# Attention over a graph on eight cores: one small step moves from VectorE to ScalarE, and one wait of TensorE is split

## The edit

Two things change. The weights of the third pair (`make_weights(LAST - 1)`) are made by ScalarE in two steps, between its cut of the last z of that pair and the first exponential of the next, and no longer by VectorE in one step between the reciprocal and the low part of that z. And the high products of z wait for x's high part; the wait for its low part comes later, ahead of the first product that reads it, once a pair.

```diff
@@ stage_z_high, TensorE
             claim(f, 0)
-            pe.wait_ge(xn_lo_ready, p + 1)
+            pe.wait_ge(xn_hi_ready, p + 1)
             pe.wait_ge(p_hi_ready, tile_no(i, h) + 1)
             for at, t in enumerate(halves_of(f)):
                 if at:
                     claim(f, 1)
                 for a in range(2):
+                    if a and not at and i % CP == h == 0:
+                        pe.wait_ge(xn_lo_ready, p + 1)
                     for s in range(ST):
                         z_product(i, h, t, a, 0, s, start=a == s == 0, stop=False)
@@ ScalarE's program
         cut_xn(LAST)
         cut_z(i, 1)
+        make_weights(LAST - 1)
         high_p(BY_DVE, 0)
@@ VectorE's program
         gather_sums(LAST - 1)
         invert_sums(LAST - 1)
-        make_weights(LAST - 1)
         cut_z(i, 1)
         shift(BY_DVE, 0)
```

## The program it belongs to

```python
# x: 2048 x 256, adj: 2048 x 2048, Wq, Wk, Wv: 256 x 2048, Wout: 2048 x 256, 8 heads
q, k, v = ((x @ W).reshape(8, 2048, 256) for W in (Wq, Wk, Wv))
a = einsum('hnd,hmd->hnm', q, k) * 256 ** -0.5 + adj + adj
a = where(adj == 0, -1000000.0, a)
a = where(adj == 0, 0.0, softmax(a, axis=-1))
o = einsum('hnm,hmd->hnd', a, v).transpose(1, 0, 2).reshape(2048, 2048)
out = layernorm(x + o @ Wout)          # eps 1e-5, no affine part
```

## Where the time went without the edit

| | |
|---|---|
| time of the kernel | median 412.5 us of 3 runs (391.79 to 439.71) |
| profiled execution | 391.71 us; span of its slowest core 389.9 us |
| granted clock, either die | 0.996 |
| TensorE (PE) busy | 380.7 us, 98% of the span |
| VectorE (DVE) / GpSimd (POOL) / ScalarE (ACT) busy | 276.9 / 185.3 / 164.1 us |
| chain that ended last | PE 94%, DVE 2%, DMA 2%, issue 1% |
| TensorE's waits by releaser | ident at the start 1.9, keymax 0.8, p_hi (line 690) at the start 0.5, z_lo 0.2 us |

### Its profile

One profiled execution on the slowest core, in us unless ns is written; L12 is line 12 of the kernel. 1 busy time (PEld: TensorE's weight loads), 2 busy tenths in 40 slices (PEclk: granted clock), 3 DMA queues, 4 the chain that ended last, 5 costly groups with the idle time before them and its releaser, 6 DMA issues.

```text
span 389.9 us, 5752 instructions; the slowest of 8 cores (388.3 to 389.9 us)
## 1 busy us (share of the span) xinstructions
PE 380.7 (98%) x1728; PEld 315.8 (81%) x1728; DVE 276.9 (71%) x363; ACT 164.1 (42%) x192; POOL 185.3 (48%) x113
## 2 busy tenths in 40 slices
PE   7999999999999999999999999999999999999994
PEld 7878888888888888888888888888888887778883
DVE  2889877689687488855747398774728598798664
ACT  4552442363533423653341712835170613577521
POOL 0378852469544516664452704757180702248410
PEclk9999999999999999999999999999999999999998
DMA  7766200010000001020000001021000000001000
GB/s 205 237 205 181 91 0 3 0 54 2 1 0 2 0 2 55 2 81 27 2 0 2 1 0 56 1 83 27 0 2 0 0 2 1 28 1 29 0 0 29
DMA packets 5213, 13.74 MB, mean 35 GB/s; under 512 B 576, under 2 KB 1344, under 8 KB 5184
## 3 DMA queue, kind: packets, MB, share of 16 engines
q1 hardware_dynamic: 4896, 13.11, 11.0%
q10 hardware_dynamic: 288, 0.26, 0.2%
HBM read 13.11 MB, written 0.26 MB: 34 GB/s over the span
## 4 chain that ended last, share of the span: by engine, by line
PE 94%; DVE 2%; DMA 2%; issue 1%; SPq 0%; ACT 0%; DVEq 0%; ACTq 0%
PE ps_ring L465 23%; PE ps_ring L439 22%; PE ps_o L494 21%; PE ps_ring L417 15%; PE ps_ring L429 7%; PE ps_o L558 2%; PE ps_ring L359 2%; DMA logits<-wk_second 2%; PE ps_ring L558 1%; PE ps_o L359 0%; PE ps_ring L398 0%; DVE keymax L1147 0%; DVE z_lo L1215 0%; DVE acc L1297 0%; DVE logits L1131 0%
## 5 line engine op out<-in xcount | busy, mean ns | idle before, releaser
L972 POOL TENSOR_TENSOR logits<-logits,maxes 128x1024 f32<-128x1024 f32 x23 | 54.9, 2410 | 82.4 <-DVE keymax L1147 55.4
L783 ACT ACTIVATE z_hi<-ps_ring 128x1024 fp32r<-128x1024 f32 (+1 forms) x35 | 29.2, 854 | 101.8 <-PE ps_ring L465 101.8
L1115 DVE TENSOR_TENSOR qk_lo<-ps_ring,qk_hi 128x1024 fp32r<-128x1024 f32 (+1 forms) x34 | 34.6, 1031 | 42.5 <-ACT qk_hi L752 42.5
L752 ACT ACTIVATE qk_hi<-ps_ring 128x1024 fp32r<-128x1024 f32 (+1 forms) x34 | 29.0, 870 | 44.5 <-PE ps_ring L429 44.5
L1215 DVE TENSOR_TENSOR z_lo<-ps_ring,z_hi 128x1024 fp32r<-128x1024 f32 (+1 forms) x35 | 34.7, 1008 | 18.1 <-ACT z_hi L783 18.1
L1207 DVE TENSOR_TENSOR p_lo<-logits,p_hi 128x1024 fp32r<-128x1024 f32 x32 | 43.2, 1372 | 4.0 <-ACT logits L773 4.0
L1131 DVE TENSOR_TENSOR logits<-ps_ring,bias 128x1024 f32<-128x1024 f32 (+1 forms) x39 | 39.5, 1028 | 7.0 <-PE ps_ring L439 6.5
L1147 DVE TENSOR_TENSOR keymax<-keymax,logits 128x512 f32<-128x512 f32 x48 | 36.0, 750 | 6.5 <-DVE logits L1131 4.0
L768 ACT ACTIVATE p_hi<-logits 128x1024 fp32r<-128x1024 f32 x32 | 33.8, 1055 | 14.2 <-DVE logits L1202 11.9
L465 PE MATMUL ps_ring<-p_hi,xa_hi 128*128 128x512 f32 x128 | 39.7, 391 | 0.0
L465 PE MATMUL ps_ring<-p_hi,xa_lo 128*128 128x512 f32 x128 | 39.5, 389 | 0.0
(11 more groups left out here) (184 smaller groups left out, 711.8 us busy)
## 6 DMA issues: line engine op xcount, KB each, us to landing
bias<-adj_t SPq DMA_DIRECT2D x4, 512.0 KB, 8.1
wo_raw<-wout SPq DMA_DIRECT2D x8, 256.0 KB, 4.6
logits<-wv SPq DMA_DIRECT2D x4, 512.0 KB, 4.6
staging<-x_n SPq DMA_DIRECT2D x4, 512.0 KB, 5.0
logits<-wk_t SPq DMA_DIRECT2D x3, 512.0 KB, 10.0
staging<-x_t SPq DMA_DIRECT2D x3, 512.0 KB, 4.2
staging<-x_first SPq DMA_DIRECT2D x2, 256.0 KB, 6.7
wo_raw<-wq_t ACTq DMA_DIRECT2D x2, 128.0 KB, 3.3
```

What stands on the lines that cost most here:

```text
L972: pool.tensor_tensor(tile, tile, maxes[:, h, :].unsqueeze(1).to_broadcast([P, WIDE // R, R]), ALU.subtract).then_inc(shifted, 1)
L1115: done = dve.tensor_tensor(lo, ps[:, banks, :].rearrange("p t (h r) -> p t h r", h=2), hi, ALU.subtract)
```

## Measured

The edit saved 0.59% of the run time.

| | before | after |
|---|---|---|
| median of all runs | 392.24 us (7 runs, lowest 391.32) | 389.61 us (7 runs, lowest 389.24) |
| ratio of the compared runs | | 0.9941, 95% interval 0.9913 to 0.9969 |
| span of the slowest core, profiled | 389.9 us | 388.0 us |

By the ratio the kernel is faster by 0.6%, or 2.3 us of 392; the forecast was 390.3 us. Runs in which the cores of a die had a lower granted clock (412 to 440 us, before and after) are left out of the ratio.

The account below looks back on a forecast made before the run. The prediction took TensorE to bound the kernel, busy for 380.7 of 389.9 us. From 391.7 us it took off 1.4 us for the last turn and nothing for the split wait: 390.3 us, range 388.8 to 393.0.

Parts of the forecast that it names:

- loses about 1.6 us at the last turn: At keymax's transposes and z_lo, TensorE loses about 1.6 us in all and gets back some 1.4 us.
- The weights are held behind GpSimd's cut of x's low part: At the turn to the last pair, VectorE's third-pair weights take 1.59 us, against 0.163 us at the kernel's end.
- both read two operands from SBUF: At the last turn, the claimed condition for VectorE's 1.59 us weights instruction being held behind GpSimd's cut.
- z_lo, the step behind the weights: At the last turn, z_lo starts at 326.0 in place of 327.43 and runs its usual 1.23 us, not held.
- ScalarE pays nothing for the weights: Before the exponential, two ScalarE steps of 0.28 us fit in 4.05 us of idle and cost nothing.
- The rival: ScalarE waits for the reciprocal before the exponentials and delays z's products: about 1 us, 392.7 us; no separate chance given.
- Waiting for x's high part alone frees nothing: At z's high products, no xa_lo waits are listed; xa_lo is ready at 327.5, six microseconds before use: no gain.
- The sum: For the whole kernel, 391.7 us less the last turn's 1.4 us gives 390.3 us.

## Review

### Why the prediction was right, and where it was not

The main cause of the measured gain is that a tiny VectorE instruction was held behind a GpSimd instruction at a place where TensorE waited for VectorE's next steps. With the weights alone moved to ScalarE TensorE's stretch from its first o product at the last turn to its first product of the last y fell from 54.46 to 53.00 us, and the kernel took 0.9964 of its time. With the weights left on VectorE and only GpSimd's cut of x started after them, the instruction fell from 1.59 to 0.17 us, that stretch to 53.08 us, the time to 0.9967. Of the 2.12 us that the traces of the whole change show, 1.45 come from this turn.

1. *TensorE bounds the kernel and loses about 1.6 us at the last turn, of which 1.4 us come back.* Right: 1.45 us came back. The loss itself was a little larger: its weight loads idled 1.15 us ahead of the transposes of keymax and 0.61 us at z_lo, 1.76 us in all. Afterwards 0.21 us and nothing were left.

2. *The weights are held behind GpSimd's cut of x's low part.* Right: when only that cut was moved behind them, they took 0.17 us.

3. *...since both read two operands from SBUF.* Not shown to be the condition. With the weights left on VectorE but made in two steps that read one tensor each, and the second factor as a scalar per partition, the first step was held as well (1.60 us), and the time stayed at 1.0004 of the kernel before. The scalar lies in SBUF too, so these steps still read two operands from there; but the additions to acc, told below, read a tensor and such a scalar from SBUF and were not held. The Trainium skill, GPSIMD Engine Reference, section 1 (Specifications), says that SBUF's interfaces are shared with VectorE and that GpSimd contends with VectorE's instructions that have two SBUF inputs or run in a two-port mode. The first case agrees with the 1.59 us; whether the one-tensor step ran in such a mode no run here shows.

4. *z_lo, the step behind the weights, reads PSUM and is not held.* Right: it took 1.23 us beside the cut, and started as soon as z_hi was there, after 0.23 us of idle.

5. *ScalarE pays nothing for the weights.* Right: both steps together took 0.49 us, and 2.04 us of idle followed until VectorE's shift. The rival, a ScalarE that holds up the exponentials, did not come about.

6. *Waiting for x's high part alone frees nothing, as no wait for xa_lo is listed and xa_lo is ready six microseconds before use.* Wrong. The six microseconds were those of the last turn, and I took them for all turns, though TensorE takes this wait at the others too. At the first of the two middle turns GpSimd's cut ended at 164.83 us and z's first weights were loaded at 165.04, 0.21 us later, with an idle of 0.15 us in front that the profile put down to "issue": a real wait, though not listed as one for xa_lo. With this wait alone moved behind the first products of z, the stretch up to the last turn fell from 315.57 to 315.19 us; with the whole change it fell to 315.11. That is about 0.2 us at each of two turns. The times alone (0.9995, 0.9976 to 1.0014) cannot show it.

7. *The sum, 391.7 - 1.4 = 390.3 us.* It measured 389.6. Of the 0.7 us between them the traces give 0.46 to the missed wait and 0.21 to the stretch behind the last y, told below, which nobody forecast.

### What to carry to other kernels

A small instruction that takes ten times its usual time is worth a look at the other engines' rows: where its end coincides with the end of a GpSimd instruction, move either of the two, and judge the gain by what the following steps release. Before a wait is called free, look at every place where it is taken, not at one, and read the small idles put down to "issue" against the end of each semaphore's producer: here a gap of 0.2 us right behind that end was a wait. Gains of 0.1% or less are seen in stretches between one engine's own instructions on all cores, where the times do not resolve them.

### What the runs showed of the hardware that was not expected

VectorE's larger cuts were held too. p_lo, the low part of the probabilities, reads two SBUF tensors and takes 1.22 us as a rule. It took 2.16 us at the first middle turn: it started at 163.75 and ended at 165.91, 1.08 us after GpSimd's cut did (164.83). GpSimd is held as well when it comes second; from the timeline of the kernel before:

```profile
89.42 1.23 DVE L1207 TENSOR_TENSOR p_lo<-logits,p_hi 128x1024 fp32r<-128x1024 f32 x1
89.53 2.28 POOL L988 TENSOR_TENSOR p_sum<-p_sum,logits 128x512 f32<-128x512 f32 x1 [0.18 <-ACT logits L773]
```

GpSimd's sum takes 1.30 us elsewhere. In all six kernels, on all cores, a sum that began while a p_lo or a maximum over two SBUF tensors was running ended 1.14 to 1.17 us after that step did. A p_lo that began behind such a sum ended 1.08 to 1.11 us after the sum. So of these steps the one that came second ended almost its whole usual time after the other, and its row counts the time of being held as busy.

A step with an SBUF tensor, a scalar per partition and an operand in PSUM was not held; the timeline of the kernel before, each engine by itself:

```profile
341.37 1.30 POOL L985 TENSOR_TENSOR p_sum<-logits 128x512 f32<-128x512 f32 x1 [4.33 <-DVE p_lo L1207]
```

```profile
342.22 0.87 DVE L1290 SCALAR_TENSOR_TENSOR acc<-ps_o,weight,acc 128x256 f32<-128x256 f32 x2
```

The first of these two steps began 0.45 us before GpSimd's end (342.67), yet the pair took the 0.87 us that it takes elsewhere (0.86 us at 165.83). So it isn't the scalar alone that held the one-tensor step.

The stretch from the last y to the end took 8.66 and 8.68 us in the two kernels without the weights' instruction on VectorE at the last turn, and 8.87 to 8.91 us in the four with it, 50 us earlier. It lies in the additions to acc; before, and after:

```profile
383.45 1.67 DVE L1297 SCALAR_TENSOR_TENSOR acc<-ps_ring,weight,acc 128x256 f32<-128x256 f32 x3 [0.75 <-PE ps_ring L558]
```

```profile
381.72 1.47 DVE L1300 SCALAR_TENSOR_TENSOR acc<-ps_ring,weight,acc 128x256 f32<-128x256 f32 x3 [0.74 <-PE ps_ring L560]
```

All of it lies between the starts of the second and the third addition, 0.59 us apart on every core before and 0.40 after. It is not the hold: with GpSimd's cut moved behind the weights they were 0.61 us apart. Counted with its waits for semaphores, VectorE starts its 828th instruction 0.39 to 0.44 us behind the 827th in the kernel before and in the three that keep the weights on VectorE, whether the 827th is a wait (0.07 us to the next as a rule) or, with the weights in two steps, an addition (0.04 us). Before, this pause falls ahead of the third addition. In the two kernels with three VectorE instructions fewer (the weights and two waits) the 827th is the third addition itself, and the pause behind it (0.23 us) passes while it runs. So the 0.2 us look like an accident of the place in VectorE's program, not a part of the change's mechanism. Why VectorE pauses there is open; no run was made for it.
